# First cross-attention of a fused decoder: scores by two half arrays, negated scores with a minimum, and ScalarE's bias as the shift for half of the head groups

## The chip, the cores and the metric

The kernel runs as one program on one core of one Trainium2 chip. The metric is the device time of one execution in microseconds (us), as the median of several runs. A profiled execution gives a trace of every instruction on every engine. The engines are TensorE (PE; its weight loads are listed apart as PEld), VectorE (DVE), ScalarE (ACT), GpSimd (POOL) and SyncE (SP).

## The reference, cut to what matters

The whole kernel is a six-block decoder on x of 8 batches x 128 tokens x 128 features. Only the second block, the first cross-attention, is touched. It has 16 heads of 8 features each; the queries come from the normalised x, the keys and values from a context of 128 tokens for each batch:

```
def _L0_xattn_ref(q, k, v, Wq, bq, Wk, bk, Wv, bv, Wo, bo):   # 16 heads of 8
    qh = (q @ Wq.T + bq).reshape(B, Nq, H, D).transpose(0, 2, 1, 3)
    kh = (k @ Wk.T + bk).reshape(B, Nkv, H, D).transpose(0, 2, 1, 3)
    vh = (v @ Wv.T + bv).reshape(B, Nkv, H, D).transpose(0, 2, 1, 3)
    scale = D ** (-0.5)
    attn = jax.nn.softmax(jnp.einsum('bhqd,bhkd->bhqk', qh, kh) * scale, axis=-1)
    out = jnp.einsum('bhqk,bhkd->bhqd', attn, vh)
    return out.transpose(0, 2, 1, 3).reshape(B, Nq, C) @ Wo.T + bo
x = x + _L0_xattn_ref(_layernorm(x), ctx_1024, ctx_1024, ...)
```

## The kernel before, in words

Each block is a stage with its own instruction streams for the engines, ended by a barrier. The stage in question is `stage_cross0` (from line 809). All data is fp32. Every fp32 matmul shows in the trace as two matmul records and two weight loads, one for each of its two passes.

**Before the loop.** The keys for all 8 batches were made a stage earlier, in `ffn_act.finish` (line 785): ScalarE takes them out of PSUM with the bias bk added, into `x0kT` (features on partitions, 8 x 128 tokens along the row). The values `vall`, the queries `qT` and the normalisation are made at the start of `stage_cross0`.

**One batch.** The 16 heads are handled in four groups of four heads (`XC` = 4 groups, `XHC` = 4 heads). On GpSimd, `km` (line 851) holds the batch's keys repeated 16 times, each copy multiplied by a mask that leaves only the 8 feature rows of one head: 128 x 2048. A group's scores are one matmul (line 969) of `qT` (128 x 128, stationary) with 512 columns of `km`, over all 128 partitions, into PSUM bank k (0 to 3). VectorE then takes the group's maximum for each head (`tensor_reduce`, line 862) and subtracts it (`tensor_tensor`, line 864) from PSUM into `e` in SBUF; ScalarE takes the exponential there in place, with the scale 1/sqrt(8) (line 922). TensorE transposes the four heads' 128 x 128 blocks (line 976) into PSUM bank 4 or 5, and ScalarE copies them to `eT` (line 926). TensorE multiplies `eT` with the values and with ones (line 989; four column groups of 32 columns each, so that four heads go side by side) into bank 6. VectorE makes the reciprocal of the sums (line 870) and multiplies (line 873) into `attT`; TensorE applies Wo (line 997) into bank 7; VectorE adds the result to `xres` (line 878).

**The order.** It is written out by hand as a software pipeline of three batches, the same in every engine's `slot(n, j)`. In round n, for k from 0 to 3, TensorE issues `turn(n, k)` (the transposes of batch n) and `scores(n + 1, k)`; at k = 0 and k = 1 also one half of `values(n - 1)`, and at k = 3, ahead of the transposes, `output(n - 1)`. VectorE issues `shift(n + 1, k)` for each k, `divide(n - 1)` after k = 1 and `residual(n - 1)` after k = 3. ScalarE issues `take(n, k)` and `exp(n + 1, k)` in turn. GpSimd makes `km` for batch n once the scores of batch n - 2 are done. There are 8 batches, so nine rounds 0 to 8, the last without scores and transposes.

**The waits around the change.** `scores(n, j, k)` waits until VectorE has subtracted the same group of the batch before (semaphore `sub`), since that frees the PSUM bank. `exp` waits for `sub`. `turn` waits for `ex` (the exponential) and for the `take` of two groups before (`t_out`). The first half of `values` waits for the fourth `take` of its batch. `output` waits for `divide`.

Of the kernel before, what the change touches and what calls it, by code (L numbers as in the profile page):

```python
# [13 lines left out]
P = 128  # L14
# [572 lines left out]
def performer_ffn(S, L):  # L587
# [174 lines left out]
    class ffn_act:  # L762
# [15 lines left out]
        @staticmethod  # L778
        def finish(act):
            for f in range(2, PFB):  # L780
                ffn_act.positive(act, 0, f)
            act.wait_ge(S.in_x0, 16 * 10)
            for h in range(2):
                act.wait_ge(S.k_psum, h + 1)
                act.activation(S.x0kT[:, h * HALF:(h + 1) * HALF], psum[:, 4 + h], ACT.Identity, bias=S.x0cols[:, 1:2]
                               ).then_inc(S.kT_made, 1)
# [11 lines left out]


XH, XD = 16, 8  # L800
XC = 4
XHC = XH // XC
XG = XHC * XD
XWIDE = XG + XD
DIVIDE, OUTPUT, RESIDUAL = 1, 3, 3


def stage_cross0(nc, S, A):
    psum, ident, xres, xhat, xT = S.psum, S.ident, S.xres, S.xhat, S.xT
    with ExitStack() as c:  # L810
        sem = S.sem

        def sb(name, shape, dt=F32):
            return c.enter_context(nc.sbuf_tensor(name, shape, dt))
# [1 line left out]
        qT, kT = sb("x_qT", [P, NB * P]), S.x0kT  # L816
        vall = sb("x_v", [P, NB, XC, XHC * XWIDE])
        wide1 = sb("x_wide_ones", [P, XHC * XWIDE])
        km = sb("x_km", [P, 2, XH, P])
        mx = sb("x_max", [P, 2, XH])  # L820
        e, eT = sb("x_e", [P, 2, XH, P]), sb("x_eT", [P, 2, XH, P])
        rden, attT = sb("x_rden", [P, 2, P]), sb("x_attT", [P, 2, P])
        N = Norm(sem, "x")
        zero_v, ones_v, vps, vr, qps, qTr, xb = (sem(n) for n in (
            "x_zero", "x_ones", "x_v_psum", "x_v", "x_q_psum", "x_qT", "x_x_bo"))
        kmr, s_in, mxr, sub, ex, t_in, t_out, o_in, rd, o_out, y_in, y_out = (sem(n) for n in (
            "xl_km", "xl_s_psum", "xl_max", "xl_e_sub", "xl_e", "xl_eT_psum", "xl_eT", "xl_o_psum", "xl_rden",
            "xl_attT", "xl_y_psum", "xl_x"))

        S0, E0, T0, Y0 = 2 * XC, XC, 2, 2  # L830

        with nc.Block() as block:
            @block.sync
# [3 lines left out]
            @block.gpsimd  # L837
            def _(pool):
                pool.memset(wide1[:], 0.0).then_inc(ones_v, 1)
                pool.wait_ge(ones_v, 1)  # L840
                pool.memset(wide1[:].rearrange("p (r x) -> p r x", x=XWIDE)[:, :, 0:XD], 1.0).then_inc(ones_v, 1)
                norm_pool(pool, S, N, EPS_OUTER)
                pool.wait_ge(N.hat, 2)


                pool.sem_inc(s_in, S0)
                pool.wait_ge(S.kT_made, 2)
                pool.wait_ge(S.in_x0, 16 * 10)
                for n in range(NB):
                    pool.wait_ge(s_in, n * XC + XC)  # L850
                    pool.tensor_tensor(km[:, n % 2], kT[:, None, n * P:(n + 1) * P].broadcast_to([P, XH, P]),  # L851
                                       S.headmask[:, :, None].broadcast_to([P, XH, P]), ALU.mult).then_inc(kmr, 1)

            @block.vector
            def _(dve):
                norm_vector(dve, S, N, xres, xhat)
                dve.wait_ge(S.in_x0, 16 * 10)

                def shift(n, j, k):
                    s = psum[:, k].rearrange("p (h n) -> p h n", h=XHC)  # L860
                    dve.wait_ge(s_in, n * XC + (k + 1 + S0))
                    dve.tensor_reduce(mx[:, j, k * XHC:(k + 1) * XHC], s, AX.X, ALU.max).then_inc(mxr, 1)  # L862
                    dve.wait_ge(mxr, n * XC + (k + 1))
                    dve.tensor_tensor(e[:, j, k * XHC:(k + 1) * XHC], s,  # L864
                                      mx[:, j, k * XHC:(k + 1) * XHC, None].broadcast_to([P, XHC, P]),
                                      ALU.subtract).then_inc(sub, 1)
# [24 lines left out]
                dve.sem_inc(sub, E0)  # L891
                dve.wait_ge(N.hat, 2)
                dve.tensor_tensor(xres[:], xres[:], S.x0rows[:, 1, None, :].broadcast_to([P, NB, D]), ALU.add).then_inc(xb, 1)
                dve.wait_ge(xb, 1)
                for k in range(XC):
                    shift(0, 0, k)
                for n in range(NB + 1):
                    slot(n, n % 2)

            @block.scalar  # L900
            def _(act):
# [17 lines left out]
                def exp(n, j, k):  # L919
                    act.wait_ge(sub, n * XC + (k + 1 + E0))  # L920
                    ap = e[:, j, k * XHC:(k + 1) * XHC]
                    act.activation(ap, ap, ACT.Exp, scale=float(XD) ** -0.5).then_inc(ex, 1)  # L922

                def take(n, j, k):
                    act.wait_ge(t_in, n * XC + (k + 1))
                    act.activation(eT[:, j, k * XHC:(k + 1) * XHC].rearrange("p h n -> p (h n)"), psum[:, 4 + k % 2],
                                   ACT.Copy).then_inc(t_out, 1)

                def slot(n, j):
# [13 lines left out]
            def _(pe):  # L943
# [18 lines left out]
                pe.sem_inc(y_out, 1)  # L962
                pe.sem_inc(y_in, Y0)

                def scores(n, j, k):
                    if k == 0:
                        pe.wait_ge(kmr, n + 1)
                    pe.wait_ge(sub, n * XC + (k + 1))
                    pe.matmul(psum[:, k], qT[:, n * P:(n + 1) * P], km[:, j, k * XHC:(k + 1) * XHC].rearrange("p h n -> p (h n)"),  # L969
                              start=True, stop=True).then_inc(s_in, 1)  # L970

                def turn(n, j, k):
                    pe.wait_ge(ex, n * XC + (k + 1))
                    pe.wait_ge(t_out, n * XC + (k - 1 + T0))
                    for h in range(XHC):
                        m = pe.transpose(psum[:, 4 + k % 2, h * P:(h + 1) * P], e[:, j, k * XHC + h], ident[:])
                    m.then_inc(t_in, 1)

                def values(n, j, first, end):
# [19 lines left out]
                def slot(n, j):  # L999
                    first, second, last = parts(n)  # L1000
                    for k in range(XC):
                        if last and k == OUTPUT:
                            output(n - 1, 1 - j)
                        if second:
                            turn(n, j, k)
                        if first:
                            scores(n + 1, 1 - j, k)
                        if k < 2 and last:
                            values(n - 1, 1 - j, k * XHC // 2, (k + 1) * XHC // 2)
# [1 line left out]
                pe.wait_ge(vr, 2)  # L1011
                pe.wait_ge(ones_v, 2)
                pe.wait_ge(qTr, 2)
                for k in range(XC):
                    scores(0, 0, k)
                for n in range(NB + 1):
                    slot(n, n % 2)
# [975 lines left out]
def program(nc, A):  # L1993
    S = Shared()
    with ExitStack() as ctx:
        def sem(name):
            return ctx.enter_context(nc.semaphore(name))
# [19 lines left out]
        S.headmask = sb("headmask", [P, XH])  # L2017
# [3 lines left out]
        S.k_psum, S.kT_made = sem("k_psum"), sem("kT_made")  # L2021
# [21 lines left out]
def lay_out(i):  # L2043
# [14 lines left out]
        "headmask": c(np.repeat(np.eye(XH, dtype=np.float32), XD, 0)),  # L2058
# [48 lines left out]
```

## Time and profile before

| what | value |
|---|---|
| median of 3 runs | 688.21 us (687.16 to 689.73) |
| the profiled execution's own time | 687.9 us |
| its span, first to last instruction | 686.1 us |
| mean granted TensorE clock | 0.929 of full speed |
| PE busy over the span | 591.5 us (86%) |
| DVE busy | 469.4 us (68%) |
| ACT busy | 326.8 us (48%) |
| POOL busy | 95.5 us (14%) |

Times in the trace count from the start of the span. The busy time of an engine is the time in which at least one of its instructions was under way; matmul ends are modelled, so a matmul's duration is longer than the distance to the next one, and that distance is the better measure of what it occupies. The stage's loop over the batches runs from about 205.5 us to 276.3 us, a tenth of the span; the rest of the kernel is the same before and after.

### The profile page before, as it was taken

To read this page: it belongs to the slowest core of one execution; us is meant where nothing else is said; L and a number is where in the kernel's file an instruction comes from. 1 tells how busy PE (TensorE), PEld (TensorE's weight loads), DVE (VectorE), ACT (ScalarE), POOL (GpSimd) and SP (SyncE) were. 2 spreads that over 40 slices of the span, in tenths; PEclk is the share of its full clock that TensorE was granted. 3 is DMA by queue.
4 is the path that set the end of the run, shared out by engine and by line. 5 is a ranking of instruction groups with operands and counts; after the bars stand their busy time and mean duration, and the time that the engine had idled before them with its cause. 6 is when DMAs were issued, how large, how long until landed. Compare 5 with 4: busy or idle time off the path is not lost. (4 is left out here: it accounts for less than half of the span.)

```text
span 686.1 us, 9045 instructions
## 1 busy us (share of the span) xinstructions
PE 591.5 (86%) x3213; PEld 341.8 (50%) x3213; DVE 469.4 (68%) x1020; ACT 326.8 (48%) x515; POOL 95.5 (14%) x96
## 2 busy tenths in 40 slices
PE   3998799989688998799998478998989989897775
PEld 3443477866444555446666223554535445354434
DVE  2476465765748885544445789889898998982865
ACT  2334345533345554132221365776767767653640
POOL 1001222110164440100000200101101011000100
PEclk9999799999969999799999589999999999998657
DMA  8100000000030000410100600000000000000000
GB/s 312 12 0 0 1 1 2 1 1 1 1 93 1 1 2 2 155 28 20 31 15 1 181 0 0 1 1 1 0 1 0 1 0 1 0 0 1 1 0 32
DMA packets 11000, 15.50 MB, mean 23 GB/s; under 512 B 2768, under 2 KB 7760, under 8 KB 10704
## 3 DMA queue, kind: packets, MB, share of 16 engines
q1 hardware_dynamic: 10960, 14.97, 7.0%
q8 instruction: 24, 0.39, 0.2%
q14 instruction: 16, 0.13, 0.1%
HBM read 14.44 MB, written 0.52 MB: 22 GB/s over the span
## 5 line engine op out<-in xcount | busy, mean ns | idle before, releaser
L1592 PE MATMUL psum<-l_xnT,l_wqkv 128*128 128x512 f32 x96 | 51.6, 649 | 14.5 <-ACT l_q L1483 6.2
L1406 DVE TENSOR_TENSOR l_r<-l_r,l_t 128x1024 f32<-128x1024 f32 x48 | 57.2, 1220 | 0.1
L1406 DVE TENSOR_TENSOR l_t<-l_q 128x1024 f32<-128x1024 f32 (+1 forms) x32 | 55.5, 1753 | 0.4 <-ACT l_q L1483 0.4
L1313 POOL TENSOR_TENSOR rstd<-rstd,nhalf 128x4 f32<-128x4 f32 x16 | 24.5, 1532 | 213.1 <-DVE rstd L1350 213.1
L1078 ACT ACTIVATE m_sg<-psum 128x512 f32<-128x512 f32 x32 | 19.0, 597 | 59.4 <-PE psum L1176 59.4
L1483 ACT ACTIVATE l_q<-psum,l_cols 128x512 f32<-128x512 f32 x48 | 32.8, 683 | 26.0 <-PE psum L1592 26.0
L1112 DVE TENSOR_TENSOR m_fT<-m_sg,psum 128x512 f32<-128x512 f32 x32 | 21.9, 688 | 32.8 <-ACT m_sg L1078 32.8
L1175 PE MATMUL psum<-xT,m_wg 128*128 128x512 f32 x64 | 34.7, 625 | 1.5 <-DVE m_fT L1112 1.5
L1592 PEld LDWEIGHTS psum<-l_xnT,l_wqkv 128*128 128x128 f32 x96 | 17.5, 202 | 36.5 <-issue 22.9
L862 DVE TENSOR_REDUCE x_max<-psum 128x4 f32<-128x512 f32 x32 | 21.9, 686 | 18.0 <-PE psum L969 18.0
L1184 PEld LDWEIGHTS psum<-m_wd,m_fT 128*128 128x128 f32 x256 | 30.8, 192 | 6.7 <-issue 6.7
L922 ACT ACTIVATE x_e<-x_e 128x512 f32<-128x512 f32 x32 | 20.2, 631 | 28.8 <-DVE x_e L864 28.8
L851 POOL TENSOR_TENSOR x_km<-x0kT,headmask 128x2048 f32<-128x2048 f32 x8 | 29.7, 3716 | 28.3 <-PE psum L969 26.8
L1176 PE MATMUL psum<-xT,m_wu 128*128 128x512 f32 x64 | 33.6, 607 | 0.0
L969 PE MATMUL psum<-x_km,x_qT 128*128 128x512 f32 x64 | 32.3, 595 | 0.9 <-issue 0.9
L1641 PEld LDWEIGHTS psum<-l_wm,l_g 128*128 128x128 f32 x256 | 29.8, 192 | 3.8 <-issue 3.8
L1184 PE MATMUL psum<-m_wd,m_fT 128*128 (+1 forms) x256 | 30.8, 275 | 0.0
L1632 PE MATMUL psum<-l_xnT,l_wf 128*128 128x512 f32 x64 | 29.8, 608 | 0.7
L1641 PE MATMUL psum<-l_wm,l_g 128*128 128x128 f32 x256 | 29.9, 275 | 0.0
L1597 PE MATMUL psum<-l_q,l_minus_turn 128*128 128x512 f32 x48 | 25.6, 617 | 2.2 <-ACT l_q L1493 2.1
L1498 ACT ACTIVATE l_q<-psum,l_cols 128x512 f32<-128x512 f32 x24 | 16.5, 687 | 22.9 <-PE psum L1597 22.9
L248 DVE TENSOR_REDUCE p_diag<-p_sq 128x16 f32<-128x1024 f32 x8 | 9.8, 1220 | 25.1 <-ACT p_sq L318 25.1
(263 smaller groups left out, 1273.9 us busy)
## 6 DMA issues: line engine op xcount, KB each, us to landing
l_wqkv<-in_lwqkv_dram SPq DMA_DIRECT2D x4, 384.0 KB, 5.1
m_wg<-in_mwg_dram SPq DMA_DIRECT2D x8, 128.0 KB, 2.3
m_wu<-in_mwu_dram SPq DMA_DIRECT2D x8, 128.0 KB, 2.5
m_wd<-in_mwd_dram SPq DMA_DIRECT2D x1, 1024.0 KB, 6.9
l_wf<-in_lwf_dram SPq DMA_DIRECT2D x4, 256.0 KB, 5.4
l_wm<-in_lwm_dram SPq DMA_DIRECT2D x1, 1024.0 KB, 8.2
xres<-in_x_dram SPq DMA_DIRECT2D x1, 512.0 KB, 3.6
p_wkT<-in_pwkT_dram SPq DMA_DIRECT2D x1, 512.0 KB, 4.1
```

Of the source, the lines that this page charges most:

```text
L851: pool.tensor_tensor(km[:, n % 2], kT[:, None, n * P:(n + 1) * P].broadcast_to([P, XH, P]), S.headmask[:, :, None].broadcast_to([P, XH, P] ...
L969: pe.matmul(psum[:, k], qT[:, n * P:(n + 1) * P], km[:, j, k * XHC:(k + 1) * XHC].rearrange("p h n -> p (h n)"), start=True, stop=True).th ...
L1175: pe.matmul(psum[:, h], wg[:, j, fb * P:(fb + 1) * P], xT[:, h * HALF:(h + 1) * HALF], start=True, stop=True)
L1176: pe.matmul(psum[:, 2 + h], wu[:, j, fb * P:(fb + 1) * P], xT[:, h * HALF:(h + 1) * HALF], start=True, stop=True).then_inc(gu, 1)
L1184: m = pe.matmul(psum[:, 4 + 2 * j + h, q * P:(q + 1) * P], fT[:, j, 2 * fb + h, q * P:(q + 1) * P], wd[:, one(e * MFB + fb), :].rearrange( ...
L1313: pool.tensor_tensor(S.rstd[:, h], S.rstd[:, h], S.nhalf[:, 0:HB], ALU.pow).then_inc(N.rstd, 1)
L1406: dve.tensor_tensor(out, x, y, op).then_inc(ham, 1)
L1483: act.activation(Q[:, h, 2 * (c_ % 2), KQV[c_ // 2]], psum[:, Q_BANK[n]], ACT.Identity, bias=cols[:, l, LQB + c_:LQB + c_ + 1]).then_inc(q ...
L1592: pe.matmul(psum[:, Q_BANK[n]], wqkv[:, l, ORDER[n]], xnT[:, h], start=True, stop=True).then_inc(q_in, 1)
L1597: pe.matmul(psum[:, Q_BANK[X_AT[n]]], turn_[:], Q[:, u % 2, 3, KQV[n]], start=False, stop=True, skip_group_check=True).then_inc(red, 1)
L1632: pe.matmul(psum[:, 4 + f % 3], wf[:, l, f * P:(f + 1) * P], xnT[:, h], start=True, stop=True).then_inc(h_in, 1)
L1641: m = pe.matmul(psum[:, 7, k * P:(k + 1) * P], gT[:, h, f, k * P:(k + 1) * P], wm[:, l * LFB + f], start=False, stop=(f == LFB - 1 and k = ...
```

## The change

Four things change together, all in the first cross-attention.

1. **Half arrays.** The mask covers 8 heads in each half of the 128 feature rows, so `km` shrinks to 128 x 1024: rows 0 to 63 hold heads 0 to 7, rows 64 to 127 heads 8 to 15. A group's matmul contracts over 64 rows only. Groups 0 and 2 (upper and lower half of the rows) are issued as a pair at k = 0, groups 1 and 3 at k = 2 (`GROUPS` = 0, 2, 1, 3). There are still 32 score matmuls of 512 columns.
2. **Negated, scaled keys.** The keys leave PSUM times -1/sqrt(8) with a bias of -bk/sqrt(8); a small ScalarE instruction makes that bias first. So the scores in PSUM are negated and scaled; the maximum becomes a minimum, and the shift is minimum minus score.
3. **Two ways to shift.** For the first group of each pair VectorE still writes the shifted scores to SBUF and ScalarE takes one exponential of 512 columns. For the second VectorE only takes the minimum, and ScalarE computes exp(minimum - score) straight from PSUM, in four instructions of 128 columns, one for each head, with the minimum as bias.
4. **Waits.** The scores of a pair wait for `sub` and, for the second group's bank, for `ex` of the batch before.

```
+            act.activation(S.x0nbk[:], S.x0cols[:, 1:2], ACT.Copy, scale=NEG).then_inc(S.nbk_made, 1)
+            act.wait_ge(S.nbk_made, 1)
             for h in range(2):
                 act.wait_ge(S.k_psum, h + 1)
-                act.activation(S.x0kT[...], psum[:, 4 + h], ACT.Identity, bias=S.x0cols[:, 1:2]
+                act.activation(S.x0kT[...], psum[:, 4 + h], ACT.Identity, bias=S.x0nbk[:], scale=NEG
...
+NEG = -float(XD) ** -0.5
+XB, XR = 2, 64
+XHB = XH // XB
+GROUPS = (0, 2, 1, 3)
...
-                    pool.tensor_tensor(km[:, n % 2], kT[:, None, ...].broadcast_to([P, XH, P]), ...
+                    pool.tensor_tensor(km[:, n % 2], kT[:, None, ...].broadcast_to([P, XHB, P]), ...
...
+                def shift(n, j, i):
+                    k = GROUPS[i]
+                    s, h = psum[:, k].rearrange("p (h n) -> p h n", h=XHC), slice(k * XHC, (k + 1) * XHC)
+                    dve.wait_ge(s_in, n * XC + (i + 1 + S0))
+                    dve.tensor_reduce(mn[:, j, h], s, AX.X, ALU.min).then_inc(mnr, 1)
+                    if i % 2 == 0:
+                        dve.wait_ge(mnr, n * XC + (i + 1))
+                        dve.tensor_tensor(e[:, j, h], mn[:, j, h, None].broadcast_to([P, XHC, P]), s, ALU.subtract).then_inc(sub, 1)
...
+                def exp(n, j, i):
+                    k = GROUPS[i]
+                    if i % 2 == 0:
+                        act.wait_ge(sub, n * XC // 2 + i // 2 + 1)
+                        ap = e[:, j, k * XHC:(k + 1) * XHC]
+                        m = act.activation(ap, ap, ACT.Exp)
+                    else:
+                        act.wait_ge(mnr, n * XC + (i + 1))
+                        for r in range(XHC):
+                            h = k * XHC + r
+                            m = act.activation(e[:, j, h], psum[:, k, r * P:(r + 1) * P], ACT.Exp, bias=mn[:, j, h:h + 1], scale=-1.0)
+                    m.then_inc(ex, 1)
...
+                def scores(n, j, first):
+                    if first == 0:
+                        pe.wait_ge(kmr, n + 1)
+                    if n:
+                        pe.wait_ge(sub, (n - 1) * XC // 2 + first // 2 + 1)
+                        pe.wait_ge(ex, (n - 1) * XC + first + XB)
+                    for k in GROUPS[first:first + XB]:
+                        rows_, c_ = slice(k // XB * XR, k // XB * XR + XR), k % XB * XHC
+                        pe.matmul(psum[:, k], qT[rows_, n * P:(n + 1) * P], km[rows_, j, c_:c_ + XHC].rearrange("p h n -> p (h n)"),
+                                  start=True, stop=True).then_inc(s_in, 1)
...
                         if second:
                             turn(n, j, k)
-                        if first:
+                        if first and k % XB == 0:
                             scores(n + 1, 1 - j, k)
```

`turn` and `take` use `GROUPS[i]` for the heads and i % 2 for the PSUM bank; `values`, `divide`, `output` and `residual` stay as they are.

## Rows read from the trace of the kernel before

**Rows 1.** Busy time by engine in one of the loop's rounds, and granted clock
```profile
core 0: us, PE busy (x) PEld busy (x) DVE busy (x) ACT busy (x) POOL busy (x), PEclk, DMA share, GB/s
226.81:235.05 8.24, 8.00 (x94) 4.73 (x90) 6.70 (x12) 4.46 (x9) 3.61 (x2) 1.00 0.01 3
```

**Rows 2.** Groups by line, 196 to 277 us
```profile
L851 POOL TENSOR_TENSOR x_km<-x0kT,headmask 128x2048 f32<-128x2048 f32 x8 | 29.7, 3716 | 28.3 <-PE psum L969 26.8 <-POOLq L846 1.5
...
L862 DVE TENSOR_REDUCE x_max<-psum 128x4 f32<-128x512 f32 x32 | 21.9, 686 | 18.0 <-PE psum L969 18.0
```

**Rows 3.** Timeline of one round, TensorE matmuls: start, length, engine, line
```profile
227.31 1.02 PE L969 MATMUL psum<-x_km,x_qT 128*128 128x512 f32 x2
...
228.26 0.43 PE L989 MATMUL psum<-x_eT,x_v 128*32 128x128 f32 x8
...
228.94 0.40 PE L989 MATMUL psum<-x_eT,x_wide_ones 128*32 128x128 f32 x8
...
229.27 0.66 PE L976 MATMUL psum<-ident,x_e 128*128 128x128 f32 x4
...
229.76 1.02 PE L969 MATMUL psum<-x_km,x_qT 128*128 128x512 f32 x2
...
231.03 0.49 PE L997 MATMUL psum<-x0w,x_attT 128*128 128x128 f32 x2 [0.24 <-DVE x_attT L873]
...
231.35 0.60 PE L976 MATMUL psum<-ident,x_e 128*128 128x128 f32 x4
...
231.79 1.02 PE L969 MATMUL psum<-x_km,x_qT 128*128 128x512 f32 x2
```

**Rows 4.** Timeline, the steps from a score to the values
```profile
216.93 0.58 ACT L926 ACTIVATE x_eT<-psum 128x512 f32<-128x512 f32 x1
...
217.56 0.43 PE L989 MATMUL psum<-x_eT,x_v 128*32 128x128 f32 x8
...
228.37 0.69 DVE L862 TENSOR_REDUCE x_max<-psum 128x4 f32<-128x512 f32 x1 [0.81 <-PE psum L969]
...
229.09 0.69 DVE L864 TENSOR_TENSOR x_e<-psum,x_max 128x512 f32<-128x512 f32 x1
...
229.70 0.95 DVE L870 RECIPROCAL x_rden<-psum 128x128 f32<-128x128 f32 x1
229.82 0.63 ACT L922 ACTIVATE x_e<-x_e 128x512 f32<-128x512 f32 x1 [1.12 <-DVE x_e L864]
230.35 0.58 ACT L926 ACTIVATE x_eT<-psum 128x512 f32<-128x512 f32 x1
```

**Rows 5.** Timeline and matmuls of L1806 under way (x), by stretch, near 652 us
```profile
652.20 0.81 PE L1806 MATMUL psum<-y_qT,y_kT 32*128 32x128 f32 x8 [0.40 <-DVE y_wt L1746]
652.95 0.80 PE L1819 MATMUL psum<-y_w,y_oT 128*128 128x128 f32 x2
...
652.50:652.52 0.02, 0.02 (x4) 0.50 0.00 0
652.58:652.60 0.02, 0.02 (x7) 0.50 0.00 0
```

**Rows 6.** Timeline of ScalarE in the second cross-attention
```profile
644.73 0.39 ACT L1845 ACTIVATE y_e<-y_wt,y_nmax 128x128 f32<-128x128 f32 x1
645.02 0.19 ACT L1845 ACTIVATION_READ_ACCUMULATOR y_e<-y_wt,y_nmax 128x1 f32 x1
```

**Rows 7.** Timeline of ScalarE after the keys' eviction
```profile
171.64 0.60 ACT L766 ACTIVATE xT<-psum 128x512 f32<-128x512 f32 x1 [4.84 <-PE psum L706]
```

**Rows 8.** Timeline: first score, sixth and seventh batch's values, last residual
```profile
205.54 0.67 PE L969 MATMUL psum<-x_km,x_qT 128*128 128x512 f32 x1 [0.94 <-issue]
...
258.77 0.42 PE L989 MATMUL psum<-x_eT,x_v 128*32 128x128 f32 x8
...
266.47 0.42 PE L989 MATMUL psum<-x_eT,x_v 128*32 128x128 f32 x8 [0.25 <-ACT x_eT L926]
...
276.05 0.29 DVE L878 TENSOR_TENSOR xres<-psum,xres 128x128 f32<-128x128 f32 x1 [0.58 <-PE psum L997]
```

More of the change, by code:

```diff
@@ L782, in finish @@
             act.wait_ge(S.in_x0, 16 * 10)
+            act.activation(S.x0nbk[:], S.x0cols[:, 1:2], ACT.Copy, scale=NEG).then_inc(S.nbk_made, 1)
+            act.wait_ge(S.nbk_made, 1)
             for h in range(2):
                 act.wait_ge(S.k_psum, h + 1)
-                act.activation(S.x0kT[:, h * HALF:(h + 1) * HALF], psum[:, 4 + h], ACT.Identity, bias=S.x0cols[:, 1:2]
+                act.activation(S.x0kT[:, h * HALF:(h + 1) * HALF], psum[:, 4 + h], ACT.Identity, bias=S.x0nbk[:], scale=NEG
                                ).then_inc(S.kT_made, 1)
@@ L818, in stage_cross0 @@
         wide1 = sb("x_wide_ones", [P, XHC * XWIDE])
-        km = sb("x_km", [P, 2, XH, P])
-        mx = sb("x_max", [P, 2, XH])
+        km = sb("x_km", [P, 2, XHB, P])
+        mn = sb("x_min", [P, 2, XH])
         e, eT = sb("x_e", [P, 2, XH, P]), sb("x_eT", [P, 2, XH, P])
@@ L825, in stage_cross0 @@
             "x_zero", "x_ones", "x_v_psum", "x_v", "x_q_psum", "x_qT", "x_x_bo"))
-        kmr, s_in, mxr, sub, ex, t_in, t_out, o_in, rd, o_out, y_in, y_out = (sem(n) for n in (
-            "xl_km", "xl_s_psum", "xl_max", "xl_e_sub", "xl_e", "xl_eT_psum", "xl_eT", "xl_o_psum", "xl_rden",
+        kmr, s_in, mnr, sub, ex, t_in, t_out, o_in, rd, o_out, y_in, y_out = (sem(n) for n in (
+            "xl_km", "xl_s_psum", "xl_min", "xl_e_sub", "xl_e", "xl_eT_psum", "xl_eT", "xl_o_psum", "xl_rden",
             "xl_attT", "xl_y_psum", "xl_x"))
-        S0, E0, T0, Y0 = 2 * XC, XC, 2, 2
+        S0, T0, Y0 = 2 * XC, 2, 2
         with nc.Block() as block:
@@ L850, in _ @@
                     pool.wait_ge(s_in, n * XC + XC)
-                    pool.tensor_tensor(km[:, n % 2], kT[:, None, n * P:(n + 1) * P].broadcast_to([P, XH, P]),
-                                       S.headmask[:, :, None].broadcast_to([P, XH, P]), ALU.mult).then_inc(kmr, 1)
+                    pool.tensor_tensor(km[:, n % 2], kT[:, None, n * P:(n + 1) * P].broadcast_to([P, XHB, P]),
+                                       S.headmask[:, :, None].broadcast_to([P, XHB, P]), ALU.mult).then_inc(kmr, 1)
             @block.vector
@@ L857, in _ @@
                 dve.wait_ge(S.in_x0, 16 * 10)
[L859 to L866, printed above, removed]
+                def shift(n, j, i):
[6 more added lines that the diff above has]
+                        dve.tensor_tensor(e[:, j, h], mn[:, j, h, None].broadcast_to([P, XHC, P]), s, ALU.subtract).then_inc(sub, 1)
                 def divide(n, j):
@@ L889, in slot @@
                                 residual(n - 1)
-                dve.sem_inc(sub, E0)
                 dve.wait_ge(N.hat, 2)
@@ L916, in _, with take @@
                     act.activation(qT[:, h * HALF:(h + 1) * HALF], psum[:, 6 + h], ACT.Identity, bias=S.x0cols[:, 0:1]).then_inc(qTr, 1)
[L919 to L926, printed above, removed]
+                def exp(n, j, i):
[10 more added lines that the diff above has]
+                    m.then_inc(ex, 1)
+                def take(n, j, i):
+                    k = GROUPS[i]
+                    act.wait_ge(t_in, n * XC + (i + 1))
+                    act.activation(eT[:, j, k * XHC:(k + 1) * XHC].rearrange("p h n -> p (h n)"), psum[:, 4 + i % 2],
                                    ACT.Copy).then_inc(t_out, 1)
@@ L963, in _, with turn @@
                 pe.sem_inc(y_in, Y0)
-                def scores(n, j, k):
-                    if k == 0:
+                def scores(n, j, first):
+                    if first == 0:
                         pe.wait_ge(kmr, n + 1)
[L968 to L974, printed above, removed]
+                    if n:
[5 more added lines that the diff above has]
+                                  start=True, stop=True).then_inc(s_in, 1)
+                def turn(n, j, i):
+                    k = GROUPS[i]
+                    pe.wait_ge(ex, n * XC + (i + 1))
+                    pe.wait_ge(t_out, n * XC + (i - 1 + T0))
                     for h in range(XHC):
-                        m = pe.transpose(psum[:, 4 + k % 2, h * P:(h + 1) * P], e[:, j, k * XHC + h], ident[:])
+                        m = pe.transpose(psum[:, 4 + i % 2, h * P:(h + 1) * P], e[:, j, k * XHC + h], ident[:])
                     m.then_inc(t_in, 1)
@@ L1013, in _ @@
                 pe.wait_ge(qTr, 2)
-                for k in range(XC):
+                for k in range(0, XC, XB):
                     scores(0, 0, k)
@@ L2016, in program @@
         S.x0kT = sb("x0kT", [P, NB * P])
-        S.headmask = sb("headmask", [P, XH])
+        S.headmask = sb("headmask", [P, XHB])
         S.in_x0, S.in_router, S.in_wd, S.in_l, S.in_wp, S.in_wm, S.in_y, S.in_r = (sem(f"in_{n}") for n in (
@@ L2020, in program @@
         S.in_wqkv, S.in_wf = ([sem(f"in_{n}{l}") for l in range(LL)] for n in ("wqkv", "wf"))
-        S.k_psum, S.kT_made = sem("k_psum"), sem("kT_made")
+        S.k_psum, S.kT_made, S.nbk_made = sem("k_psum"), sem("kT_made"), sem("nbk_made")
+        S.x0nbk = sb("x0nbk", [P, 1])
         S.in_expert = [sem(f"in_expert{j}") for j in range(2)]
@@ L2057, in lay_out @@
         "ctxT": c(i["ctx_1024"].transpose(2, 0, 1).reshape(D, -1)),
-        "headmask": c(np.repeat(np.eye(XH, dtype=np.float32), XD, 0)),
+        "headmask": c(np.tile(np.repeat(np.eye(XHB, dtype=np.float32), XD, 0), (XB, 1))),
         "router": i["L0_ffn_router_kernel_DE"],
```

## The prediction, made before the changed kernel ran

> **What bounds the kernel now.** I read the page for the stage's place, then the groups by line, the busy time by round, and the timeline of one round. The loop runs from 205.54 us to 276.34 us, 70.8 us [rows 8]; only this stretch can change by much. From the first batch's values at 217.56 us [rows 4] to the sixth's at 258.77 [rows 8] there are five equal rounds of 8.24 us. In such a round TensorE is busy for 8.00, VectorE 6.70, ScalarE 4.46, GpSimd 3.61, at full clock [rows 1]. The reader is to see that TensorE sets the pace and VectorE is not far behind.
>
> TensorE's round in distances from start to start [rows 3]. A score matmul is 1.02 long for two passes of 0.59 each, so its passes start 0.43 apart and it occupies 0.86. Half of the values starts at 228.26 and the next transposes at 229.27; the last eight records start at 228.94 and each eight takes 0.22, so the work ends at 229.16 and 0.11 is lost. The same loss stands ahead of the values (227.31 + 0.86 = 228.17, start 228.26). So a change between the full array and the column form costs about 0.11. Four transposes take 0.49 after such a change (229.27 to 229.76) and 0.44 without (231.35 to 231.79), the difference being a weight load that couldn't be made ahead. The output takes 0.32 (231.03 to 231.35). Sum: transposes 2 x 0.49 + 2 x 0.44 = 1.86, scores 4 x 0.86 = 3.44, values 2 x 0.90, output 0.32, four changes of form 0.44: 7.86. With the wait for `attT` ahead of the output (229.76 + 0.86 = 230.62 to 231.03: 0.41) it is 8.27, against 8.24 seen. So the terms are good to some hundredths.
>
> **Half arrays: what they remove.** Four score matmuls become two pairs. If the halves run together a pair takes 0.86, so 1.72 leaves each round. The nearest rows are four 32-row tiles in the second cross-attention [rows 5]: 0.3 us after the start only four of the eight records are under way, so all four tiles run their first pass together. They have 128 columns and not 512, so this carries over but isn't the same thing. Bounds for a pair: 0.86 (together) and 1.72 (one after the other). I take 0.86.
>
> **What they add.** A row form is another form of the array. TensorE's order becomes turn, scores, values, turn, values, turn, scores, output, turn: seven changes of form instead of four. The only row for leaving a row form [rows 5] is at half clock: the second passes start at about 652.58, 128 columns take 0.21 there (twice the 0.11 of a transpose), so they end at 652.79, and the next matmul starts at 652.95: 0.16. I take 0.11 as in [rows 3], with 0.05 and 0.20 as bounds, and 0.10 for the exposed weight load ahead of each pair (bounds 0.05, the transposes' own, and 0.20). The Trainium skill, "TensorEngine Tiling (Array Packing)", section "Key Properties", says that changing the tiling mode drains TensorE, which speaks against this change; the gaps of 0.11 agree, and it gives no figure by which the sum would differ.
> TensorE's own round: 1.86 + 2 x 0.96 + 1.80 + 0.32 + 7 x 0.11 = 6.67.
>
> **VectorE.** A reduction to its subtraction takes 0.72, a subtraction to the next instruction 0.61 [rows 4]. Two of four subtractions go: 2 x 1.33 + 2 x 0.62 + 0.95 + about 0.6 for its small ones = 5.5 a round, below 6.67. Minimum for maximum and swapped operands cost nothing: the same elements from the same PSUM. So `attT` comes earlier and the 0.41 ahead of the output goes.
>
> **ScalarE.** Two exponentials of 512 columns (0.53 to the next [rows 4]) are replaced by eight of 128. The nearest row has such an instruction with a bias from memory: 0.39 long, the next one 0.29 after its start [rows 6]. Bounds 0.13 (a quarter of the 0.53 of 512 columns) and 0.39 (its whole length); I take 0.30. ScalarE's round: 4 x 0.50 for the copies + 2 x 0.53 + 8 x 0.30 = 5.5; at 0.39 it is 6.2, still below. It would bind only from 0.49. The two direct groups hold ScalarE's queue for 1.2 each; the copies queued behind them then start some 0.4 after their transposes are done, but TensorE asks for those PSUM banks only 0.7 or more later, so this delays nobody.
>
> **GpSimd** halves from 3.6 to about 1.85 per batch. It sat idle for 26.8 us waiting for scores [rows 2]: worth nothing. **The bias instruction** at the keys' eviction is ScalarE's, about 0.2 with a wait of about 0.2 behind it; behind it are two evictions, and then ScalarE waits 4.84 for TensorE [rows 7]. Worth nothing; without that cover 0.4. No DMA and no SP instruction moves.
>
> **What is late next.** Scores of the second pair are now both issued at k = 2, and the first half of the values of batch n needs ScalarE's fourth copy, which stands in ScalarE's queue behind the exponential of the third group. That makes a round-trip. From the end of the transposes at k = 2: change of form 0.11, load 0.10, pair 0.86, to VectorE 0.20 (228.17 to 228.37), reduction to subtraction 0.72, to ScalarE 0.73 (229.09 to 229.82), exponential to copy 0.53, copy to values 0.63 (216.93 to 217.56) [rows 4]: 3.88. Then TensorE: values 0.90, change 0.11, transposes 0.49, 0.11, values 0.90, 0.11, transposes 0.49: 3.11. Together 6.99, more than TensorE's own 6.67. So TensorE waits about 0.3 ahead of `values`, and the round is 7.0. The wait for `ex` of the second bank isn't the last: that exponential ends over 1 us before the pair is due.
>
> **The sum.** Five rounds at 8.24 - 7.0: -6.2. From the sixth values to the seventh, 7.70 now [rows 8] since one pair's turn has no scores; the round-trip has the same length there: -0.7. Opening, 205.54 to 217.56: VectorE's groups are shorter, the pairs' loads and the banks' release take most of that back; between 0 and 0.6, I take 0.2 less. From the seventh values on, 9.9 us, there are no scores: 0. Total -7.1. The profiled execution's 687.9 (span 686.1) becomes 680.8, and the median, 0.3 above it, becomes 681.1.
>
> **Rivals.** A measurement of this kernel can tell about 0.5%, 3.4 us.
> 1. *TensorE alone sets the pace* (VectorE or ScalarE respond sooner than in these rows): 6.67 a round, 6 x 0.33 more: 679.1. For it: the round-trip is only 0.3 longer. Against: each step in it is read from a row.
> 2. *Dear changes of form*: 0.20 rather than 0.11 for the row form's four a round and 0.20 for each load. TensorE's sum becomes 6.67 + 0.36 + 0.20 = 7.23 and passes the round-trip (7.18): six times 0.24 more, 682.6. At about 0.3 for each change the gain would be down to 0.5%.
> 3. *A pair overlaps by one pass only.* If matmuls start in program order and a matmul's second pass waits for its first, the second half starts 0.43 late and the pair takes 1.29. TensorE's sum is 6.67 + 0.86 = 7.53: five rounds -3.5, the sixth -0.5, the opening 0: 684.2. Against it: by this rule, four tiles of two passes couldn't be in their first passes together, as [rows 5] show. The Trainium skill, "TensorE: Matmul & The Clock Gate", section "The mechanism", says that matmuls keep strict order in start and end; that is this rival's rule, and it holds only if the passes of one matmul stand next to each other in the order.
> 4. *Slower: each half counts as its own form.* Halves run one after the other with a change and a load between them. Place: inside each pair. TensorE's sum: 6.67 + 1.72 + 2 x 0.21 = 8.81, so +0.57 a round, five rounds +2.9, opening +0.6: 691.7. It decides where a round passes 8.9. For it: a pair of 512 columns over 64 rows is nowhere in the trace. Against: [rows 5]. If halves only ran in a row without that price the round would be 8.4 and the time about 689.
> 5. *The change doesn't do what it says* (no half form at all; each matmul uses the whole array): no change of form, scores back at 3.44; the round 7.9, from the 0.41 saved: 686. The second cross-attention's forms are listed as 32*128 with the same slicing, so it is unlikely.
>
> **How the numbers follow.** Forecast 0.60, rival 1 0.12, rival 2 0.10, rival 3 0.09, rival 4 0.05, rival 5 and the mild case of 4 together 0.04. The range reaches from rival 1 down to 678.8 and over rivals 2 and 3 to 685.4. Faster: forecast, 1, 2 (nearly all), half of 3: 0.85. Same: the rest of 3, most of 5: 0.10. Slower: 0.05. The likeliest case's own range is 679.5 to 682.8.
>
> **What would show it.** Matmuls of L969's successor marked 64*128, a pair of four records about 1.45 long, two of them under way at any time; two groups of VectorE subtractions gone (x16 left, 0.69 each); exponentials of 128x128 from PSUM, 64 of them, at 0.39 each; rounds of 7.0 us; a TensorE idle time of about 0.3 ahead of the values, released by ScalarE's copy of `x_eT`; none ahead of the output. Wrong it would be if a pair takes over 1.6, if gaps of over 0.2 stand around the pairs, or if ScalarE shows no idle time.

## The result, and the profile after

The changed kernel takes 677.87 us (median of 6, 676.93 to 679.79) against 689.1 us for the kernel before in the same comparison (median of 6). The ratio is 0.9846 with a 95% interval of 0.9826 to 0.9865, so 9 to 12 us faster. The forecast was 681.1 with a range of 678.8 to 685.4: the direction was right, the gain too small, and the range missed it by 1 us.

First the loop, where the change is. Timeline of one round after, TensorE's matmuls and the first ScalarE group of the pair's direct half (start, length, engine, line):

```profile
220.72 0.49 PE L1017 MATMUL psum<-x0w,x_attT 128*128 128x128 f32 x2
...
222.01 1.13 PE L988 MATMUL psum<-x_km,x_qT 64*128 64x512 f32 x4
...
223.28 1.13 ACT L934 ACTIVATE x_e<-psum,x_min 128x128 f32<-128x128 f32 x4
...
223.44 0.42 PE L1009 MATMUL psum<-x_eT,x_v 128*32 128x128 f32 x8 [0.30 <-ACT x_eT L940]
...
226.05 0.66 PE L996 MATMUL psum<-ident,x_e 128*128 128x128 f32 x4
...
226.63 1.13 PE L988 MATMUL psum<-x_km,x_qT 64*128 64x512 f32 x4
...
227.69 0.49 PE L1017 MATMUL psum<-x0w,x_attT 128*128 128x128 f32 x2
```

These rows answer to [rows 3]. A round is now 227.69 - 220.72 = 6.97 us, where it was 8.24. A pair of scores, four records marked 64*128, is 1.13 long in all; one record is 0.589, so the last starts 0.54 after the first and the pair occupies 0.54 + 0.43 = 0.97. In the trace two records are under way from 222.01 and the other two join at 222.54: the first passes of both halves together, then the second passes. Four passes one behind the other would need 1.7. From the end of the pair (226.63 + 0.97 = 227.60) to the output there are 0.09, the change of form. TensorE idles 0.30 ahead of the values, released by ScalarE's copy, and no longer ahead of the output.

Busy time by engine in the same stretch, after; it answers to [rows 1]:

```profile
core 0: us, PE busy (x) PEld busy (x) DVE busy (x) ACT busy (x) POOL busy (x), PEclk, DMA share, GB/s
220.72:227.69 6.97, 6.67 (x92) 4.19 (x90) 5.41 (x9) 5.15 (x14) 1.90 (x1) 1.00 0.01 2
```

VectorE's sum fell from 6.70 to 5.41 and ScalarE's rose from 4.46 to 5.15. ScalarE's direct groups are 1.13 for four instructions of 0.376, so they stand 0.25 apart.

Timeline after: the ends of the loop and the sixth and seventh batch's values, as in [rows 8]:

```profile
204.96 1.99 PE L988 MATMUL psum<-x_km,x_qT 64*128 64x512 f32 x8 [0.98 <-ACT x_qT L921]
...
216.47 0.43 PE L1009 MATMUL psum<-x_eT,x_v 128*32 128x128 f32 x8
...
251.33 0.43 PE L1009 MATMUL psum<-x_eT,x_v 128*32 128x128 f32 x8 [0.30 <-ACT x_eT L940]
...
258.30 0.43 PE L1009 MATMUL psum<-x_eT,x_v 128*32 128x128 f32 x8 [1.35 <-ACT x_eT L940]
...
267.88 0.29 DVE L884 TENSOR_TENSOR xres<-psum,xres 128x128 f32<-128x128 f32 x1 [0.58 <-PE psum L1017]
```

The loop lasts 204.96 to 268.17, 63.2 us instead of 70.8. By its parts: opening 11.5 instead of 12.0, five rounds 34.86 instead of 41.21, the sixth to the seventh values 6.97 instead of 7.70, the rest 9.87 in both. That is 7.6 us. But the span fell from 686.1 to 676.4, by 9.7. The other 2.1 us lie outside the loop, in work that the change does not touch. From the stage's first matmul to the first score there were 14.6 us before and are 13.4 now (from the two starts below to 205.54 and 204.96); from the end of the loop to the end of the span 409.8 and 408.2; what comes ahead of the stage took 0.6 more. The stage's first matmul, before and after:

```profile
190.93 2.04 PE L946 MATMUL psum<-x0rows,ones 1*128 1x512 f32 x2 [5.81 <-PEq L2023]
191.52 2.04 PE L960 MATMUL psum<-x0rows,ones 1*128 1x512 f32 x2 [5.81 <-PEq L2044]
```

TensorE's busy time and granted clock (fourth number) just behind the loop, in stretches of 4 us, kernel before:

```profile
core 0: us, PE busy (x), PEclk, DMA share, GB/s
...
276.00:280.00 4.00, 2.77 (x6) 0.77 0.21 50
280.00:284.00 4.00, 2.85 (x12) 0.81 0.95 287
284.00:288.00 4.00, 4.00 (x18) 0.62 0.79 326
288.00:292.00 4.00, 4.00 (x6) 0.53 0.00 0
292.00:296.00 4.00, 4.00 (x10) 1.00 0.00 0
```

The same, changed kernel:

```profile
268.00:272.00 4.00, 2.93 (x4) 0.57 0.27 66
272.00:276.00 4.00, 2.62 (x13) 1.00 0.98 261
276.00:280.00 4.00, 4.00 (x21) 0.85 0.83 334
280.00:284.00 4.00, 4.00 (x8) 0.72 0.01 2
284.00:288.00 4.00, 2.46 (x7) 1.00 0.06 17
```

The clock has two levels, and a mean of 0.5 is the lower one, 1.2 GHz. It falls in both kernels behind the loop's end, where TensorE waits for the last reciprocals, the barrier and the next stage's normalisation. The reader is to compare the rows in which TensorE is busy all of the time: before, 8 us at 0.62 and 0.53; after, 8 us at 0.85 and 0.72. The same matmuls are done sooner.

### The profile page after: what moved, and what is told of

Its sections match the earlier page's. It is cut to its first block and busy times, and to the rows that moved or that the text cites. A ratio compares the mean times of both kernels' runs of the same rounds, so it can differ in the third digit from the quotient of the medians.

```text
span 676.4 us, 9085 instructions
## 1 busy us (share of the span) xinstructions
PE 578.5 (86%) x3213; PEld 335.8 (50%) x3213; DVE 458.8 (68%) x1004; ACT 332.6 (49%) x564; POOL 81.7 (12%) x96
## 5 line engine op out<-in xcount | busy, mean ns | idle before, releaser
L869 DVE TENSOR_REDUCE x_min<-psum 128x4 f32<-128x512 f32 x32 | 21.9, 687 | 13.2 <-PE psum L988 12.5
L1139 DVE SCALAR_TENSOR_TENSOR xres<-psum,m_r,xres 128x128 f32<-128x128 f32 x64 | 18.0, 344 | 10.1 <-PE psum L1204 10.1
L66 PE MATMUL psum<-ctxT,ident 128*128 128x512 f32 x38 | 22.1, 717 | 2.4 <-PEq L2059 2.4
L1534 ACT ACTIVATE l_g<-psum,l_cols 128x512 f32<-128x512 f32 x32 | 21.9, 683 | 4.1 <-PE psum L1652 3.8
```

The lines of the kernel that those rows point to most:

```text
L66: pe.matmul(S.psum[:, bank], S.ident[:], S.ctxT[:, 0:HALF], start=True, stop=True)
L869: dve.tensor_reduce(mn[:, j, h], s, AX.X, ALU.min).then_inc(mnr, 1)
```

## The experiments

For each kernel the table gives the loop from its profile, the ratio to the kernel before with its interval, and two numbers over the executions of that kernel: the mean granted clock, and the median span less the loop ("outside"). The work outside is the same in all of them, save what a row says. "Outside" takes the loop of every execution to be as long as in the profiled one, and it hides a spread: in the kernel before it went from 614.0 to 617.3 over 23 executions. The groups of experiments ran on different chips, each with the kernel before beside it, whose median outside was 615.5 to 616.2; so a difference of under 0.7 between groups says nothing.

| kernel | round | loop | ratio | mean clock | outside |
|---|---|---|---|---|---|
| before, again (n 12) | 8.24 | 70.8 | 0.9997 (0.9986 to 1.0009) | 0.930 | 615.6 |
| changed (n 6) | 6.97 | 63.2 | 0.9846 (0.9826 to 0.9865) | 0.937 | 612.9 |
| changed, again (n 5) | 6.97 | 63.2 | 0.9860 (0.9840 to 0.9879) | 0.936 | 613.2 |
| pairs from one half (n 12) | 8.31 | 70.7 | 1.0020 (0.9995 to 1.0045) | 0.927 | 615.7 |
| no direct shift (n 6) | 6.97 | 65.3 | 0.9923 (0.9906 to 0.9940) | 0.928 | 615.7 |
| no half arrays (n 6) | 7.73 | 67.5 | 0.9954 (0.9939 to 0.9970) | 0.930 | 615.8 |
| fourth copy first (n 4) | 6.61 | 60.3 | 0.9862 (0.9844 to 0.9879) | 0.929 | 616.6 |
| one pair twice (n 5) | 6.97 | 63.7 | 0.9901 (0.9884 to 0.9918) | 0.928 | 616.5 |
| one pair three times (n 6) | 6.97 | 64.6 | 0.9887 (0.9861 to 0.9913) | 0.935 | 612.9 |
| before, filled (n 12) | 8.24 | 70.8 | 0.9965 (0.9950 to 0.9981) | 0.939 | 614.1 |
| changed, filled (n 4) | 6.97 | 63.2 | 0.9887 (0.9869 to 0.9905) | 0.932 | 615.9 |
| fourth copy first, filled (n 6) | 6.61 | 60.3 | 0.9850 (0.9823 to 0.9878) | 0.932 | 616.1 |
| before, one score four times (n 12) | 8.24 | 73.4 | 1.0014 (1.0002 to 1.0026) | 0.937 | 614.7 |

### Both kernels again

No edit.

> The kernel before, unchanged, for its granted clock and span execution by execution. Two theories on the 2.1 us of span (and some 3 us of the medians) that the changed kernel gained outside the loop of the first cross-attention. A (chance): outside the loop the two programs are the same work, and what differs is only where the half-clock stretches of TensorE fall; then the time outside the loop (span minus 70.8) differs between executions of this one kernel by 1 to 3 us, with the clock, and its mean is near 615.3. B (a cause in the change): the kernel before loses more half-clock time in nearly every execution, and its mean clock stays at about 0.929 to 0.932 while the changed kernel's stays at 0.935 to 0.940.

> The changed kernel, unchanged. Theory A (chance): ratio to the kernel before near 0.989 over more executions (loop 63.2 instead of 70.8 us, all else the same on average), so about 681. Theory B (a cause in the change): ratio again 0.983 to 0.986, about 678 to 679. In the profile the loop lasts 63.2 us and five rounds of 6.97 us whatever the clock does elsewhere.

The gain of about 10 us came back (0.986). Chance between single executions is not the cause: the mean clock is 0.930 against 0.936, and outside the loop the medians are 615.6 and 613.2. Theory B stood this far: over 5 and 12 executions the changed kernel loses less at the lower clock. Whether the change or its new length does that was the next question.

### Do the halves overlap?

```
-GROUPS = (0, 2, 1, 3)
+GROUPS = (0, 1, 2, 3)
```

> The changed kernel with the two groups of each pair taken from the same half of the rows (groups 0 and 1, then 2 and 3), so that they can't run together; every instruction, form and wait count stays. Theory of the prediction (the halves overlap fully, and that is what pays): a pair goes from 0.97 to 1.8 us from start to start, the round from 6.97 to 8.3 to 8.4 us, the loop to about 71 us, the kernel to within 2 us of the kernel before. Rival (the gain is VectorE's shorter round, not the overlap): the round stays below 7.5.

Timeline of two pairs, one behind the other, in that kernel:

```profile
229.49 1.98 PE L988 MATMUL psum<-x_km,x_qT 64*128 64x512 f32 x4
232.69 1.98 PE L988 MATMUL psum<-x_km,x_qT 64*128 64x512 f32 x4
...
237.80 1.98 PE L988 MATMUL psum<-x_km,x_qT 64*128 64x512 f32 x4
```

The pair is 1.98 long instead of 1.13, so it occupies 1.82; the round is 237.80 - 229.49 = 8.31, and the loop 70.7, against 70.8 in the kernel before. With VectorE relieved and nothing overlapping, nothing is gained in the loop. Two of its 12 executions were 7 us longer, at a clock of 0.920.

### No direct shift

```
-                    if i % 2 == 0:
+                    if True:
...
-                        pe.wait_ge(sub, (n - 1) * XC // 2 + first // 2 + 1)
-                        pe.wait_ge(ex, (n - 1) * XC + first + XB)
+                        pe.wait_ge(sub, (n - 1) * XC + first + XB)
```

> The changed kernel with all four groups shifted by VectorE again (minimum, then minimum minus score to SBUF, then one exponential of 512 columns); half arrays, keys and order stay. Theory of the prediction (round-trip from the second pair of scores over VectorE's subtraction, ScalarE's exponential and copy to the values, which has no direct group in it): the round stays at 7.0 us, within 0.1, since VectorE's sum of 4 x 1.33 + 1.5 = 6.8 is just below it; the kernel within 1 us of the changed one. Rival (VectorE becomes the bound once TensorE is relieved): round 7.2 to 7.6, 1.5 to 4 us slower than the changed kernel.

VectorE subtracts for all four groups here, and ScalarE takes one exponential of 512 columns for each. The round is as the round-trip says, 6.97: with half arrays a direct group is worth nothing in the round. VectorE is busy for 6.60 us of the round, against 6.70 in the kernel before, and yet TensorE does not wait ahead of the output. Timeline of one round:

```profile
227.71 0.69 DVE L872 TENSOR_TENSOR x_e<-x_min,psum 128x512 f32<-128x512 f32 x1
228.31 0.95 DVE L876 RECIPROCAL x_rden<-psum 128x128 f32<-128x128 f32 x1
...
228.63 1.13 PE L987 MATMUL psum<-x_km,x_qT 64*128 64x512 f32 x4
...
229.30 0.29 DVE L879 TENSOR_TENSOR x_attT<-psum,x_rden 128x128 f32<-128x128 f32 x1
...
229.69 0.49 PE L1016 MATMUL psum<-x0w,x_attT 128*128 128x128 f32 x2
```

`attT` is there at 229.59, just ahead of the output, which starts 1.06 after the start of the pair: the pair's 0.97 and the change of form. The kernel is not within 1 us of the changed one, though, but 4.6 slower. Nearly half of it is in the loop's opening. Timeline of TensorE there:

```profile
209.99 0.66 PE L995 MATMUL psum<-ident,x_e 128*128 128x128 f32 x4
212.72 1.08 PE L995 MATMUL psum<-ident,x_e 128*128 128x128 f32 x4 [2.08 <-ACT x_eT L940]
213.74 2.08 PE L987 MATMUL psum<-x_km,x_qT 64*128 64x512 f32 x4
215.75 1.15 PE L995 MATMUL psum<-ident,x_e 128*128 128x128 f32 x8
216.83 1.13 PE L987 MATMUL psum<-x_km,x_qT 64*128 64x512 f32 x4
```

In the opening VectorE has eight groups in a row, TensorE idles over 2 us, and behind that its clock is at half for a while: a pair is 2.08 long at 213.74 and 1.13 at 216.83. The first values come 13.6 us after the first score, not 11.5. So this is what the direct shift pays in the profile: a shorter opening, in which TensorE doesn't idle long. How much of the 2.1 us is VectorE's and how much the lower clock's is not separated. The rest, 2.5 us, stands in the medians as time outside the loop. The profiled execution, the fastest of the six, has 613.0 us outside, as much as the changed kernel; that the slower ones lose their time outside, and not in longer stretches at half clock in the opening, is not shown.

### No half arrays

```
-                        rows_, c_ = slice(k // XB * XR, k // XB * XR + XR), k % XB * XHC
+                        rows_, c_ = slice(0, P), k * XHC
...
-                    pool.tensor_tensor(km[...], kT[...].broadcast_to([P, XHB, P]), ...
+                    pool.tensor_tensor(km[...], kT[...].broadcast_to([P, XH, P]), ...
...
```

> The changed kernel without the half arrays: km is 128 x 2048 with one mask for 16 heads again and every score matmul takes all 128 rows; negated keys, pairs and direct shifts stay. Theory of the prediction (of the 1.27 us that a round lost, 1.72 come from the overlap less 0.5 for forms and loads, and what VectorE's relief alone is worth is the wait ahead of the output): no change of form into and out of the scores, round 7.8 to 7.9 us, loop about 68 us, some 3 us faster than the kernel before. Rival (the shift's share is the larger one): round below 7.4.

Busy time by engine in one of its rounds:

```profile
229.50:237.23 7.73, 7.73 (x92) 4.97 (x91) 5.41 (x10) 5.47 (x14) 3.61 (x1) 1.00 0.00 1
```

The round is 7.73, a little under the forecast of 7.8 to 7.9, and TensorE is busy for all of it. So negated keys, scores in pairs and direct shifts together are worth 0.51 of a round, and the half arrays added to them 0.76. This is one order of counting. In the other order the half arrays come first, with negated keys and pairs but no direct shift: that kernel has the whole 1.27, and the direct shift adds nothing to the round. Neither kernel tells the pairs of scores from VectorE's relief, so the 0.51 can't be put down to VectorE alone. The kernel is 3.0 us faster than the one before, as forecast, and its time outside is 615.8, that of the kernel before.

### The round-trip

```
                     for k in range(XC):
-                        if second:
+                        if second and k < 3:
                             take(n, j, k)
+                        if second and k == 2:
+                            take(n, j, 3)
                         if first:
                             exp(n + 1, 1 - j, k)
```

> The changed kernel with one step moved in ScalarE's order: the fourth copy of transposed blocks stands ahead of the third exponential group, so that it no longer waits for VectorE's shift of the next batch. Theory of the prediction (the round of 6.97 us is set by the round-trip scores, VectorE, ScalarE's exponential and copy, values, 0.3 us longer than TensorE's own 6.67): the idle 0.29 to 0.30 ahead of the values goes, the round falls to 6.65 to 6.70, the last round with scores to about 5.9, the loop from 63.2 to 60.5 us. Rival (TensorE's own work is 6.97 and the idle is only shown there): round stays at 6.97. Beyond the loop, the theory that TensorE's clock depends on when the loop ends allows another 0 to 2 us either way.

Busy time by engine in one of its rounds:

```profile
227.32:233.93 6.61, 6.61 (x93) 4.19 (x91) 5.41 (x9) 5.46 (x14) 1.90 (x1) 1.00 0.00 1
```

The idle time is gone, the round is 6.61 and the loop 60.3 us: inside the loop the theory held on each number. But the kernel is no faster: 0.9862 against 0.9860. It gets 2.9 us in the loop and gives 3.4 back outside (616.6 instead of 613.2), with a mean clock of 0.929; the expectation had allowed 2 us there.

### Does the outside depend on when the loop ends?

```
+                    if n == 4 and first == 0:
+                        for k in GROUPS[first:first + XB] * 1:      # * 2 in the second kernel
+                            pe.matmul(...same operands as below..., start=True, stop=True)
                     for k in GROUPS[first:first + XB]:
```

> The changed kernel with one pair of score matmuls of the fifth batch issued twice (0.86 us more of busy TensorE in mid-loop; nothing else moves). It asks whether the time outside the loop depends on when the loop ends. If it does (TensorE's half-clock stretches after the loop fall otherwise): span minus loop, 413.2 us in the changed kernel's profile, moves by 0.5 to 2 us, and the kernel gets slower by something other than 0.5 to 0.9 us, while its mean clock leaves 0.936. If it doesn't: 0.5 to 0.9 us slower, same clock.

> As the kernel with one pair of scores issued twice, with that pair issued three times: 1.7 us more of busy TensorE in mid-loop. If the time outside the loop depends on when the loop ends: slower by under 0.8 or over 2.2 us, with a mean clock that leaves 0.936. If it doesn't: 1.4 to 1.7 us slower, same clock.

The first makes the loop 0.5 us longer and the median span 3.8 (by the ratios, each to the kernel before beside it, 2.8). All of its five executions (680.23 to 682.20) are slower than all eleven of the changed kernel (676.93 to 679.93), so this is clear of the noise, and it is more than was expected: outside went up by 3.3, not by 0.5 to 2. The second makes the loop 1.4 longer and the median span only 1.1. That met neither branch of its expectation, and alone it would fit an outside that stays. But its executions fall apart: four have 612.3 to 613.0 us outside and two 616.8 to 617.0, in one and the same kernel. The two kernels' intervals overlap (0.9884 to 0.9918 and 0.9861 to 0.9913), so it is not shown that the one with more work is the faster. TensorE's clock behind the loop with one pair twice, stretches as above:

```profile
272.00:276.00 4.00, 1.65 (x9) 0.93 0.75 269
276.00:280.00 4.00, 3.73 (x17) 0.50 0.87 349
280.00:284.00 4.00, 4.00 (x5) 0.50 0.01 4
284.00:288.00 4.00, 4.00 (x9) 0.79 0.00 0
```

And with one pair three times:

```profile
272.00:276.00 4.00, 3.71 (x5) 0.57 0.50 118
276.00:280.00 4.00, 2.85 (x19) 1.00 0.94 323
280.00:284.00 4.00, 4.00 (x17) 1.00 0.53 222
284.00:288.00 4.00, 3.58 (x9) 1.00 0.00 0
```

In the first, the lower level falls on 8 us of dense matmuls. In the second it falls on the extra matmuls that only keep the engine busy at the stage's start, and the dense ones all run at full clock. What is behind the loop takes 411.2 us in the one profile and 406.0 in the other, with the same program. In the changed kernel's profile it took 408.2; there the loop began at the same moment as in the first of the two (204.96 and 204.92), so only the extra pair stands between these two profiles. The second profile's loop began 1.9 us later (206.82), ahead of anything that was added; so its 406.0 belongs to that start too. Shown is that the time behind the loop isn't fixed and moves with the half-clock stretches. Whether the moment of the loop's end alone decides it is not shown: the two executions of 617 us say that something else has a part.

The same question was put to the kernel before, with three extra score matmuls:

```
+                    if n == 4 and k == 0:
+                        for _ in range(3):
+                            pe.matmul(...same operands as below..., start=True, stop=True)
```

> The kernel before, with one score matmul of the fifth batch issued four times (three extra, 2.6 us of busy TensorE in mid-loop; the waits ahead of the outputs can take back up to 0.4). It asks whether the 615.6 us outside the loop belong to the kernel before or to the moment at which its loop ends. If to the moment: the time outside the loop moves by 1 us or more either way and the kernel gets slower by something clearly other than the loop's 2.2 to 2.6 us, with another mean clock. If to the kernel: 2.2 to 2.6 us slower, clock 0.930, outside 615.6.

The loop is 2.6 us longer, the kernel 1.5 (689.84 against 688.33; by the ratio's interval 0.1 to 1.8), the mean clock 0.937 and not 0.930. Outside is 614.7, a shift of 0.9 from 615.6, just under the 1 that was expected, and of 1.0 from the 615.7 of its own comparison. The kernel before has no fixed outside either.

### The idle time in the last round filled

```
                         if last and k == OUTPUT:
+                            if n == NB:
+                                keep_warm(pe, S, 0, 1)
                             output(n - 1, 1 - j)
+                            if n == NB:
+                                keep_warm(pe, S, 0, 1)
```

> The kernel before, with two extra TensorE matmuls of 512 columns (0.86 us each) into a free bank in the last round of the loop, one ahead of the last output, where TensorE waits 1.4 us, and one behind it, ahead of the stage's end. Theory (what was gained outside the loop came from half-clock stretches behind the loop, which depend on where TensorE idles there): the loop stays at 70.8 us within 0.3, and TensorE's half-clock stretches behind it get shorter or move; the time outside the loop changes by 1 to 3 us. Rival (half-clock stretches there do not depend on this idle time): nothing outside changes by more than 0.5 us.

> The changed kernel with the same two extra matmuls in the last round. The same theory: with the idle time filled in both kernels, their times outside the loop agree within 1 us, and the difference between the two is that of the loops, 7.6 us, and not the 10 us of the unfilled pair. Rival: it stays at 10 us.

> The kernel with the fourth copy ahead of the third exponential group in ScalarE's order (loop 60.3 us), with the same two extra matmuls. If the filled idle time makes the part outside the loop the same for all: 2.9 us faster than the changed kernel so filled, 10.5 us faster than the kernel before so filled. If it doesn't: no faster than the changed kernel, as without the filling.

The loops stayed as they were. Outside, the kernel before gained 1.5 us, as its theory had it, and the changed one lost 2.7 to 3 (all four of its executions, from 680.37 on, are slower than all eleven without the filling), so that the two are 5.8 us apart, not 7.6 and not 10. The expectation that the outside would become equal is wrong, and so is the rival that nothing happens. The third kernel is 2.7 us faster than the changed kernel so filled, close to the 2.9 of the loops, since the two stand alike outside; it is 8.5 faster than the kernel before so filled, not 10.5. No version was clearly faster than the changed kernel: 0.9850 and 0.9862 against 0.9846 and 0.9860.

## Why the prediction was wrong, point by point

- **A pair in 0.86 plus 0.10 for the load:** 0.97. Right, and shown by the pairs from one half to be what the half arrays live on. The 0.10 lies between the passes, not ahead of the pair. The length given as a sign, about 1.45 for the four records, was wrong: it is 1.13, which is what 0.54 and a record of 0.589 make; 1.45 doesn't fit the prediction's own pair of 0.86.
- **0.11 for each change of form:** 0.09 to 0.11. Right. The Trainium skill, "TensorEngine Tiling (Array Packing)", section "Key Properties", says that changing the tiling mode drains TensorE; the trace agrees, at a small price: the gap is there around each pair. With the wait ahead of the values gone the round is 6.61, against 7.73 without half arrays: 1.12 of the 1.72 us are left when the extra changes of form and loads are paid (0.60, forecast 0.53). The round-trip takes another 0.36, which leaves the 0.76.
- **TensorE's own round 6.67:** the profile has 6.67 busy, and 6.61 as a round once the wait is taken away. Right.
- **The wait ahead of the output goes, since VectorE is relieved:** it went, but the reason given isn't needed. The kernel with all four subtractions has no such wait either.
- **The round-trip of 6.99:** 6.97, with the idle time of 0.3 where it was forecast; moving one copy removed it. Right. This is rival 1's refutation, too.
- **ScalarE at 0.30 for a direct instruction:** 0.25. It changes no round.
- **Opening, 0.2:** 0.5. Too small by 0.3, inside its bounds. Without the direct shift the opening is 2.1 us longer than with it, so the term was worth more thought.
- **The rivals on the halves:** none came. The Trainium skill, "TensorE: Matmul & The Clock Gate", section "The mechanism", says that matmuls start and end strictly in order. If the two passes of one matmul stood next to each other in that order, the pair would be 1.29; the trace has 0.97, with the two first passes together and the two second passes behind them. So here the passes of the two halves alternate.
- **The step that failed: "only this stretch can change by much".** The sum of the loop was 7.1 and the loop gave 7.6, within 0.5; with nothing else moved that would have been about 680.6, inside the range. But the time outside was taken as fixed at the profiled execution's, a term put at nothing without a reason, and it fell by 2.1 us in the profile and by about 2.5 in the medians. The half-clock stretches of TensorE fell elsewhere: mean clock 0.930 before, 0.936 after. That is a quarter of the whole gain, and with it the range was missed. No term, rival or bound stood for it. Since the median outside lay between 612.9 and 616.6 us in these kernels, the range should have been some 3 us wider downward and 1 upward.

What stays open: by which rule the outside comes out as it does. The runs show that work put into mid-loop or into idle time changes it, by kernels that differ in nothing else, and the clock rows show where; they don't give a rule by which it could be forecast, and executions of one kernel differ by 3 us and more. Of the 1.2 us that the part between the stage's first matmul and its first score lost in the profile of the changed kernel, it is shown that it isn't the change's: the kernel with pairs from one half has the same code there and 14.6 us, and the changed kernel with its last round filled, which is the same up to that round, has 14.7.

## What to carry to other kernels

Read the loop's sum and the kernel's time as two things: a distance from start to start in the trace tested each step of this change to 0.1 us, while the time outside moved by up to 3.7 us with work that only shifted in time. Where TensorE waits at the borders of stages, give a forecast a term of that size either way, and judge a change of 1 us by the stage's own rows and not by the total. In a hand-written pipeline, look for the copy that stands in a queue behind next batch's work: it closed the round-trip that bound this loop, and one swap took 0.36 us from each round.

## What was not expected of the hardware

- A loop made 0.5 us longer by extra work cost 3.8 us in the median, 2.8 by the ratios (0.9901 against 0.9860, mean clock 0.928 against 0.936). With the loop 1.4 longer the cost was 1.1 in the median (mean clock 0.935), but with two of six executions 4 us above the others.
- Two fp32 matmuls from different halves of the rows ran their first passes together and then their second passes: 0.97 us for the pair, against 1.82 from one half.
- Two matmuls put into the last round of the loop, where TensorE idles, helped one kernel (0.9997 to 0.9965) and harmed the other (0.9860 to 0.9887), though the loop's length stayed the same in both.
- An idle time of 2 us in the opening of the loop was followed by a stretch at half clock: a pair of 1.13 us took 2.08.
